# One-hots compare with an iota row held in PSUM, and the second stream scales its rows straight from PSUM

## The chip, the cores and the metric

The kernel runs on one core of a Trainium2 chip. The metric is the device time of one execution in microseconds (us); the time of a version is the median over its runs.

## The reference, cut to what matters

A layer norm of `x` [6250, 256] feeds a graph attention over 200,000 edges and a linear-attention mixer; a second graph attention (131,072 edges, 16 columns) then ranks four experts, whose sum is weighted by the two best. Both graph attentions end in the same form:

```python
e = es[src] + ed[dst];  e = where(e >= 0, e, SLOPE * e)
m = segment_max(e, dst);  ex = exp(e - m[dst])
alpha = ex / segment_sum(ex, dst)[dst]
out = segment_sum(alpha[:, :, None] * z[src], dst)      # 4 heads
```

The first one has rows of 256 + 4 sums (4 heads of 64 columns, and the weights), the second one rows of 16 + 4 sums. In front of the output stands `x + sum over experts of gate * (gelu(xn @ W1 + b1) @ W2 + b2)`.

## The kernel before, in words

Edges are sorted by destination and cut into chunks of 128, one edge per partition. A chunk is summed by one matmul: its scaled rows against a one-hot matrix [128 edges, 128 destinations of the window], which VectorE makes with a `tensor_tensor` `is_equal` of the local destination of each edge (`e.dst`, SBUF, repeated over 128 columns) and the iota row `c.row` (SBUF, repeated over the chunks). The rows of the source nodes are fetched by GpSimd with one indirect DMA per chunk, 128 rows each.

**First stream**, `stream`: 62 bundles of 26 chunks. GpSimd gathers chunk after chunk into `G` (two bundles deep; each gather of bundle j waits until the same chunk of bundle j-2 has been scaled). ScalarE scales 22 chunks of a bundle by the edge weights with four ACTIVATEs each (L1467), VectorE the other 4 (L1622); TensorE multiplies (L1528) into four PSUM buffers; VectorE adds each product to the sums of its window (L1642). `hot` (L1558) makes the one-hots of 13 chunks at a time, twice per bundle, at chunks 5 and 18. Between the chunks the score path of the next bundle (pack, scans, shift, fade) and the mixer's steps are written into each engine's order by hand.

**Second stream**, `edge_stream`: 38 bundles of 32 chunks; `G` is six bundles deep, and the gathers of a bundle wait for the one `scale` (L2335) that frees its slot. Per bundle: PE turns the score rows (`p_row`), VectorE shifts them, ScalarE takes the exponential (L2276), PE turns weights and chunk maxima into one bank (`p_w`, `p_x`), ScalarE copies the weights to SBUF (`W`, L2282) and copies weights and maxima into the extra columns of `ZW` (L2285, L2287, semaphore `joined`); VectorE scales the gathered rows by `W` into `ZW` (L2335, `scaled`); PE waits for both and for the one-hots (L2305, 8 chunks at a time, four per bundle) and multiplies 32 chunks (L2238). Around this the experts' steps are spread, 12 per bundle, in one list: `turn` (transposes 128 normalised rows), `up` (two matmuls of 512 columns, then a Gelu on ScalarE, L2085) and `down` (four matmuls of 256 columns, then an add on VectorE, L2106). Eight of the 12 stand in front of the turning of the weights, four (the late part) behind it. Every `up` waits for the Gelu of the one before, as there is one PSUM buffer. The list repeats every three bundles; the late parts are up, down, up, down twice, and then (in bundles 1, 4, 7, ...) down, turn, up, down.

The orders in which the late part stands, on the three engines:

```python
# ScalarE:  exp; fade(j-1); copy W; two copies to ZW (joined); experts late; copy_states(j-1); spread_marks(j)
# VectorE:  combine(j-1); hot(j,0); hot(j,1); scale(j); experts late; hot(j,2); hot(j,3)
# TensorE:  turn p_w and p_x; experts late; wait scaled, joined; 32 chunks
```

Of the kernel before, what the change touches and what calls it, by code (L numbers as in the profile page):

```python
# [5 lines left out]
ALU = mybir.AluOpType  # L6
# [6 lines left out]
P = 128  # L13
# [122 lines left out]
def bcast(ap, shape):  # L136
    return ap.to_broadcast(shape)
# [1185 lines left out]
def stream(nc, kept, c, sem, d, g, e, x, wqkv, wout, gamma, key_max):  # L1323
# [31 lines left out]
    with ExitStack() as s2:  # L1355
# [26 lines left out]
        p_w, p_f = pq[:, 0, P:P + ROWS], pq[:, 1, ROWS + 2:ROWS + 2 + H]  # L1382
        mix = Mix(nc, s2, c, sem, d, x, wqkv, wout, gamma, key_max)
# [167 lines left out]
        def _(dve):  # L1551
            link = Chain(dve, link_step)

            def hot(piece):
                if piece >= 2:
                    dve.wait_ge(multiplied, (piece - 1) * PIECE)
                cut = slice(piece * PIECE, (piece + 1) * PIECE)
                dve.tensor_tensor(OH[:, piece % 2], bcast(e.dst[:, cut].unsqueeze(2), [P, PIECE, P]),  # L1558
                                  bcast(c.row[:].unsqueeze(1), [P, PIECE, P]), ALU.is_equal).then_inc(onehot, 1)
# [83 lines left out]

            dve.memset(RR[:], -BIG).then_inc(cleared, 1)
# [464 lines left out]
def edge_stream(nc, kept, c, sem, d, g, e, gather, w1, b1, w2, b2):  # L2109
# [11 lines left out]
    ready, link_step, packed, e_turned, shifted, rows_weighed, w_turned, weighed, scaled, joined = (sem(t + n) for n in (  # L2121
        "_ready", "_stream_step", "_scores_packed", "_scores_turned", "_scores_shifted", "_rows_weighed", "_weights_turned",
        "_weighed", "_rows_scaled", "_columns_joined"))
# [5 lines left out]
    with ExitStack() as s2:  # L2129
        def sb(name, shape, dt=F32):  # L2130
            return s2.enter_context(nc.sbuf_tensor(t + name, shape, dt))
# [11 lines left out]
        W = sb("_edge_weights", [P, H, S])  # L2143
# [16 lines left out]
        p_x = p_w[:, P:2 * P]  # L2160
# [54 lines left out]
        def _(pe):  # L2215
            def bundle(j, first):
# [8 lines left out]
                if not first:  # L2225
                    pe.wait_ge(weighed, j)
                    pe.wait_ge(joined, j)
# [20 lines left out]
        def _(act):  # L2248
# [22 lines left out]
            for j in range(NB):  # L2271
                experts.scalar(act, j, 0)
                act.wait_ge(shifted, 2 * (j + 1))
                if j:
                    act.wait_ge(w_turned, j)
                act.activation(WR[:], AR[:], ACT.Exp).then_inc(rows_weighed, 1)  # L2276
                if j:
                    fade(j - 1)
                act.wait_ge(w_turned, j + 1)
                if j:  # L2280
                    act.wait_ge(scaled, j)
                act.copy(W[:].rearrange("p h u -> p (h u)"), p_w[:, 0:P]).then_inc(weighed, 1)  # L2282
                if j:
                    act.wait_ge(multiplied, 4 * j)
                act.copy(ZW[:, :, 0:SUMS].rearrange("p u (h f) -> p u h f", f=F)[:, :, :, E],  # L2285
                         p_w[:, 0:P].rearrange("p (h u) -> p u h", h=H))
                act.copy(ZW[:, :, SUMS:COLS], p_x.rearrange("p (h u) -> p u h", h=H)).then_inc(joined, 1)  # L2287
                experts.scalar(act, j, 1)
                if j:
                    copy_states(j - 1)  # L2290
                spread_marks(j)
# [5 lines left out]
        def _(dve):  # L2297
            link = Chain(dve, link_step)

            def hot(j, q):  # L2300
                piece = j * 4 + q
                if piece >= 2:
                    dve.wait_ge(multiplied, piece - 1)
                cut = slice(piece * PIECE, (piece + 1) * PIECE)
                dve.tensor_tensor(OH[:, q % 2], bcast(e.dst[:, cut].unsqueeze(2), [P, PIECE, P]),  # L2305
                                  bcast(c.row[:].unsqueeze(1), [P, PIECE, P]), ALU.is_equal).then_inc(onehot, 1)
# [23 lines left out]
            def scale(j):  # L2330
                slot = j % GATHERED
                dve.wait_ge(weighed, j + 1)
                if j:
# [3 lines left out]
                                  bcast(W[:].rearrange("p h u -> p u h").unsqueeze(3), [P, S, H, E]), ALU.mult  # L2337
# [37 lines left out]

            link(dve.memset(LOW[:], -BIG))
# [480 lines left out]
```

## Time and profile before

| | |
|---|---|
| median of 3 runs | 6330.85 us (6295.33 to 6339.89) |
| the profiled execution | 6304.36 us, of which the span is 6302.3 us |
| first stream | about 649 to 3236 us of the span |
| second stream | about 3696 to 6112 us |
| TensorE clock granted | 0.676 of full speed over the span |

PE is TensorE (matmuls), PEld its weight loads, DVE VectorE, ACT ScalarE, POOL GpSimd, SP SyncE. In a timeline, a row gives the start in us from the span's start, the busy us, engine, line of the kernel, operation, what it writes and reads, how many instructions are merged (x), and in brackets how long the engine was idle before and what ended that. "remote" and "issue" mean that the view shows no releasing instruction.

### The profile page before, as it was taken

The numbers are of one execution on the slowest core, as the hardware profiler recorded it, in microseconds if no ns is written. First come the engines' busy times: TensorE is split into PE (matmuls) and PEld (weight loads), VectorE is DVE, ScalarE is ACT, GpSimd is POOL, SyncE is SP. The second block draws the span as 40 slices with busy tenths as digits, with TensorE's granted clock in tenths as the row PEclk, the third lists the DMA queues.
The fourth block names the chain that finished last, engine by engine and source line by source line (L and its number), as shares of the span: only waits on it lengthen the run. The fifth ranks groups of instructions, "written<-read, shape, count | busy, mean of one in ns | idle before, by whom it ended". The sixth has DMA issues, their size and how long they took to land. (4 is left out here: it accounts for less than half of the span.)

```text
span 6302.3 us, 59062 instructions
## 1 busy us (share of the span) xinstructions
PE 3506.0 (56%) x14771; PEld 2498.1 (40%) x14771; DVE 2866.5 (45%) x6626; ACT 2142.1 (34%) x7100; POOL 3219.1 (51%) x3144
## 2 busy tenths in 40 slices
PE   5546366666666666665551543555555555455660
PEld 4445244444444444443341432334334333343450
DVE  8746345555556666665563631222222222222336
ACT  4100355555557777775540000111111111121220
POOL 0166666666666666666643664544544534445200
PEclk8655577767677777776665556777667676676765
DMA  3256333333334444433321541111111112453216
GB/s 108 74 159 208 101 93 91 91 91 91 92 98 109 111 110 110 110 107 94 90 76 40 182 146 19 31 24 29 24 26 30 22 27 28 25 32 22 29 34 246
DMA packets 326840, 508.58 MB, mean 81 GB/s; under 512 B 102091, under 2 KB 249218, under 8 KB 314653
## 3 DMA queue, kind: packets, MB, share of 16 engines
q0 software_dynamic: 126320, 232.73, 18.7%
q1 hardware_dynamic: 190334, 266.01, 12.8%
q10 hardware_dynamic: 9900, 6.68, 0.3%
q8 instruction: 99, 1.62, 0.1%
q14 instruction: 187, 1.53, 0.1%
HBM read 425.57 MB, written 79.71 MB: 80 GB/s over the span
## 5 line engine op out<-in xcount | busy, mean ns | idle before, releaser
L1440 POOL DMA_INDIRECT gnn_gathered<-gnn_rows,gnn_src x1612 | 1671.1, 1037 | 900.1 <-issue 434.9
L1929 POOL DMA_INDIRECT ffn_gathered<-ffn_rows,ffn_src x1216 | 1201.2, 988 | 1269.2 <-DVE ffn_scaled L2335 813.1
L1528 PE MATMUL gnn_step_ps<-gnn_scaled,gnn_dst_onehot 128*128 128x260 f32 x3224 | 1284.0, 532 | 742.5 <-ACT gnn_scaled L1467 253.0
L1467 ACT ACTIVATE gnn_scaled<-gnn_gathered,gnn_edge_weights 128x65 f32<-128x65 f32 x5456 | 1384.2, 336 | 708.2 <-remote 351.6
L1528 PEld LDWEIGHTS gnn_step_ps<-gnn_scaled,gnn_dst_onehot 128*128 128x128 f32 x3224 | 730.6, 253 | 1124.7 <-ACT gnn_scaled L1467 366.3
L1642 DVE TENSOR_TENSOR gnn_sums<-gnn_sums,gnn_step_ps 128x260 f32 x1612 | 682.3, 423 | 733.5 <-remote 286.3
L2054 PE MATMUL exp_hidden_ps<-exp_xn_turned,exp_w 128*128 128x512 f32 (+1 forms) x832 | 525.1, 768 | 470.3 <-ACT exp_hidden L2085 291.0
L2238 PE MATMUL ffn_sum_ps<-ffn_scaled,ffn_dst_onehot 128*128 128x24 f32 x2432 | 395.3, 321 | 391.1 <-issue 286.0
L2085 ACT ACTIVATE exp_hidden<-exp_hidden_ps,exp_b 128x512 f32<-128x512 f32 (+1 forms) x208 | 137.8, 662 | 1306.8 <-remote 754.9
L2238 PEld LDWEIGHTS ffn_sum_ps<-ffn_scaled,ffn_dst_onehot 128*128 128x128 f32 x2432 | 394.1, 255 | 397.6 <-issue 287.3
L2054 PEld LDWEIGHTS exp_hidden_ps<-exp_xn_turned,exp_w 128*128 128x128 f32 x832 | 187.7, 250 | 640.1 <-ACT exp_hidden L2085 315.4
L2062 PE MATMUL exp_out_ps<-exp_w,exp_hidden 128*128 128x256 f32 x1568 | 424.5, 419 | 0.0
L2062 PEld LDWEIGHTS exp_out_ps<-exp_w,exp_hidden 128*128 128x128 f32 x1568 | 345.5, 222 | 168.6 <-issue 123.9
L2305 DVE TENSOR_TENSOR ffn_dst_onehot<-ffn_local_dst,iota_row 128x1024 f32<-128x1024 f32 x152 | 182.9, 1224 | 475.2 <-DMA gnn_bundle_ends<-gnn_step_ends 328.9
L2106 DVE TENSOR_TENSOR exp_out<-exp_out_ps,exp_b 128x256 f32<-128x256 f32 x196 | 80.9, 422 | 479.6 <-PE exp_out_ps L2062 354.1
L2074 ACT COPY exp_xn_turned<-exp_turn_ps 128x256 f32<-128x256 f32 x49 | 18.2, 372 | 788.0 <-PE exp_turn_ps L2043 787.2
L1738 POOL DMA_INDIRECT ffn_keys<-edges_sorted,edges_unit_place x192 | 223.8, 1165 | 92.8 <-issue 58.2
L1558 DVE TENSOR_TENSOR gnn_dst_onehot<-gnn_local_dst,iota_row 128x1664 f32<-128x1664 f32 x124 | 233.7, 1885 | 0.1
L2348 DVE TENSOR_SCALAR ffn_missing<-ffn_sum_ps 128x64 f32<-128x64 f32 x76 | 16.8, 221 | 439.6 <-DMA gnn_bundle_ends<-gnn_step_ends 372.0
L2321 DVE TENSOR_TENSOR_SCAN ffn_maximum_until<-ffn_resets_of_rows,ffn_row_ps 128x128 f32<-128x128 f32 x38 | 15.9, 419 | 324.0 <-remote 303.2
L1738 POOL DMA_INDIRECT ffn_keys<-mid_late_keys,mid_late_unit x102 | 109.4, 1073 | 88.1 <-DMA mid_late_unit<-late_unit 57.4
L885 POOL IOTA gnn_step_id_i<- 128x13 int32 x1 | 0.1, 149 | 274.0 <-POOLq L151 274.0
(424 smaller groups left out, 4624.3 us busy)
## 6 DMA issues: line engine op xcount, KB each, us to landing
nn_local_rows_everywhere<-gnn_local_rows SPq DMA_DIRECT2D x52, 1024.0 KB
fn_local_rows_everywhere<-ffn_local_rows SPq DMA_DIRECT2D x40, 1024.0 KB
gnn_gathered<-gnn_rows,gnn_src POOLq DMA_INDIRECT x1612
expert_rows<-exp_out SPq DMA_DIRECT2D x196, 128.0 KB
sum_expert_rows<-expert_rows SPq DMA_DIRECT2D x12, 2048.0 KB, 16.6
ffn_gathered<-ffn_rows,ffn_src POOLq DMA_INDIRECT x1216
ffn_kept_states<-ffn_states SPq DMA_DIRECT2D x38, 384.0 KB
mix_xn_transposed<-xn_transposed SPq DMA_DIRECT2D x98, 128.0 KB
```

Source lines behind the costliest of these rows:

```text
L1440: pool.indirect_dma_start(out=G[:, n, u, :], out_offset=None, in_=d[t + "_rows"], in_offset=bass.IndirectOffsetOnAxis(ap=e.src[:, st:st + ...
L1467: last = act.activation(ZW[:, st % BUF, h * F:(h + 1) * F], G[:, i % 2, u, h * F:(h + 1) * F], ACT.Copy, scale=W[:, i % 2, h, u:u + 1])
L1528: pe.matmul(ps[:, st % BUF, 0:g.row], OH[:, st // PIECE % 2, u % PIECE, :], ZW[:, st % BUF, :], start=True, stop=True).then_inc(multiplied, 1)
L1558: dve.tensor_tensor(OH[:, piece % 2], bcast(e.dst[:, cut].unsqueeze(2), [P, PIECE, P]), bcast(c.row[:].unsqueeze(1), [P, PIECE, P]), ALU.i ...
L1642: dve.tensor_tensor(to, to, ps[:, st % BUF, 0:g.row], ALU.add).then_inc(added, 1)
L1738: pool.indirect_dma_start(out=self.out, out_offset=bass.IndirectOffsetOnAxis(ap=self.unit[:, v:v + 1], axis=0), in_=self.keys[:, v * UNIT: ...
L1929: pool.indirect_dma_start(out=self.out[:, j % GATHERED, u, :], out_offset=None, in_=self.rows, in_offset=bass.IndirectOffsetOnAxis(ap=self ...
L2054: last = pe.matmul(self.PH[:, 0:w], self.W1[:, e, k, q * P:(q + 1) * P], self.XT[:, i % 2, k, 0:w], start=k == 0, stop=k == 1)
L2062: last = pe.matmul(self.PO[:, n % 2, 0:D], self.HT[:, e % 2, h, q * P:(q + 1) * P], self.W2[:, e, h, :], start=h == 0, stop=h == self.HC - 1)
L2085: act.activation(self.HT[:, e % 2, q, 0:w], self.PH[:, 0:w], ACT.Gelu, bias=self.B1[:, e, q:q + 1]).then_inc(self.gelu, 1)
L2238: last = pe.matmul(ps[:, u // HALF, u % HALF * COLS:(u % HALF + 1) * COLS], OH[:, u // PIECE % 2, u % PIECE, :], ZW[:, u, :], start=True, ...
L2305: dve.tensor_tensor(OH[:, q % 2], bcast(e.dst[:, cut].unsqueeze(2), [P, PIECE, P]), bcast(c.row[:].unsqueeze(1), [P, PIECE, P]), ALU.is_eq ...
```

## The change

The iota row is copied once, ahead of each stream, from SBUF into 128 free columns of a PSUM bank (`p_iota`), and both one-hot comparisons read it there instead of from SBUF. In the second stream the SBUF tile `W`, ScalarE's copy into it and the semaphore `weighed` are gone; VectorE's `scale` waits for PE's transposes (`w_turned`) and reads the weights from PSUM. ScalarE, which reads the same bank for its two copies to `ZW`, now waits for `scaled` of the same bundle ahead of them.

```diff
 # stream
+        p_iota = pq[:, 1, 2 * P:3 * P]
...
                 dve.tensor_tensor(OH[:, piece % 2], bcast(e.dst[:, cut].unsqueeze(2), [P, PIECE, P]),
-                                  bcast(c.row[:].unsqueeze(1), [P, PIECE, P]), ALU.is_equal).then_inc(onehot, 1)
+                                  bcast(p_iota.unsqueeze(1), [P, PIECE, P]), ALU.is_equal).then_inc(onehot, 1)
...
+            link(dve.tensor_copy(p_iota, c.row[:]))
 # edge_stream
-        W = sb("_edge_weights", [P, H, S])
...
-        p_x = p_w[:, P:2 * P]
+        p_x, p_iota = p_w[:, P:2 * P], p_row[:, P:2 * P]
...
                 if not first:
-                    pe.wait_ge(weighed, j)
                     pe.wait_ge(joined, j)
...
-                act.wait_ge(w_turned, j + 1)
-                if j:
-                    act.wait_ge(scaled, j)
-                act.copy(W[:].rearrange("p h u -> p (h u)"), p_w[:, 0:P]).then_inc(weighed, 1)
+                act.wait_ge(scaled, j + 1)
                 if j:
                     act.wait_ge(multiplied, 4 * j)
                 act.copy(ZW[:, :, 0:SUMS].rearrange("p u (h f) -> p u h f", f=F)[:, :, :, E],
...
-                                  bcast(c.row[:].unsqueeze(1), [P, PIECE, P]), ALU.is_equal).then_inc(onehot, 1)
+                                  bcast(p_iota.unsqueeze(1), [P, PIECE, P]), ALU.is_equal).then_inc(onehot, 1)
...
-                dve.wait_ge(weighed, j + 1)
+                dve.wait_ge(w_turned, j + 1)
...
-                                  bcast(W[:].rearrange("p h u -> p u h").unsqueeze(3), [P, S, H, E]), ALU.mult
+                                  bcast(p_w[:, 0:P].rearrange("p (h u) -> p u h", h=H).unsqueeze(3), [P, S, H, E]), ALU.mult
...
+            link(dve.tensor_copy(p_iota, c.row[:]))
```

## Rows read from the trace of the kernel before

**Rows 1.** The page, part 5: the two gathers; instructions, busy us, mean ns, idle, releaser.

```profile
L1440 POOL DMA_INDIRECT gnn_gathered<-gnn_rows,gnn_src x1612 | 1671.1, 1037 | 900.1 <-issue 434.9
L1929 POOL DMA_INDIRECT ffn_gathered<-ffn_rows,ffn_src x1216 | 1201.2, 988 | 1269.2 <-DVE ffn_scaled L2335 813.1
```

**Rows 2.** Windows of both streams: length, busy PE, PEld, DVE, ACT, POOL (instructions), clock.

```profile
649.00:3236.00 2587.00, 1632.45 (x5004) 1082.29 (x5004) 1466.94 (x3622) 1584.23 (x5923) 1660.13 (x1601) 0.71 0.36 97
...
3696.00:6112.00 2416.00, 1331.42 (x5041) 945.77 (x5041) 565.56 (x1099) 410.53 (x710) 1062.79 (x1099) 0.70 0.21 28
```

**Rows 3.** POOL's waits in the first stream: total us, times, longest.

```profile
POOL gnn_gathered L1440 <- DVE gnn_scaled L1622: 226.3, 94, 5.9
POOL gnn_gathered L1440 <- ACT gnn_scaled L1467: 202.5, 258, 4.0
```

**Rows 4.** Instructions by tile and line: ns min/median/max, first and last start.

```profile
L1440 POOL DMA_INDIRECT gnn_gathered<-gnn_rows,gnn_src x1612: 940/946/2647, 634.6 to 3183.0; - x180
...
L1642 DVE TENSOR_TENSOR gnn_sums<-gnn_sums,gnn_step_ps x1612: 410/425/427, 680.4 to 3236.9; 128x260 f32 x180
...
L1622 DVE TENSOR_TENSOR gnn_scaled<-gnn_gathered,gnn_edge_weights x248: 402/422/481, 678.5 to 3234.1; 128x260 f32<-128x260 f32 x124
...
L2364 DVE TENSOR_TENSOR ffn_chunk_sums<-ffn_sum_ps,ffn_fades x76: 721/731/740, 3868.8 to 6115.4; 128x320 f32<-128x320 f32 x76
```

**Rows 5.** Timeline of the first stream, around one one-hot instruction.

```profile
1505.48 0.95 POOL L1440 DMA_INDIRECT gnn_gathered<-gnn_rows,gnn_src  x1 [2.61 <-DVE gnn_scaled L1622]
...
1506.46 1.88 DVE L1558 TENSOR_TENSOR gnn_dst_onehot<-gnn_local_dst,iota_row 128x1664 f32<-128x1664 f32 x1
...
1506.73 2.43 POOL L1440 DMA_INDIRECT gnn_gathered<-gnn_rows,gnn_src  x1 [0.30 <-issue]
```

**Rows 6.** Timeline of the first stream, where a bundle ends.

```profile
1515.78 0.60 PE L1528 MATMUL gnn_step_ps<-gnn_scaled,gnn_dst_onehot 128*128 128x260 f32 x2
...
1524.47 0.95 POOL L1440 DMA_INDIRECT gnn_gathered<-gnn_rows,gnn_src  x1 [0.30 <-issue]
...
1528.00 2.02 ACT L1467 ACTIVATE gnn_scaled<-gnn_gathered,gnn_edge_weights 128x65 f32<-128x65 f32 x8 [8.85 <-remote]
...
1529.34 0.95 POOL L1440 DMA_INDIRECT gnn_gathered<-gnn_rows,gnn_src  x1 [3.92 <-ACT gnn_scaled L1467]
```

**Rows 7.** Timeline of the second stream, bundle 18 around its `scale`.

```profile
4992.63 0.33 ACT L2287 COPY ffn_scaled<-ffn_weight_ps 128x128 f32<-128x128 f32 x1
...
4994.06 1.28 ACT L2085 ACT_TABLE_LOAD   x1 [1.10 <-PE exp_hidden_ps L2054]
4995.36 0.69 ACT L2085 ACTIVATE exp_hidden<-exp_hidden_ps,exp_b 128x512 f32<-128x512 f32 x1
...
4996.10 1.98 PE L2054 MATMUL exp_hidden_ps<-exp_xn_turned,exp_w 128*128 128x512 f32 x4 [0.39 <-ACT exp_hidden L2085]
4997.73 0.69 DVE L2335 TENSOR_TENSOR ffn_scaled<-ffn_gathered,ffn_edge_weights 128x512 f32<-128x512 f32 x1
4997.92 1.89 PE L2062 MATMUL exp_out_ps<-exp_w,exp_hidden 128*128 128x256 f32 x8
...
4999.64 6.19 PE L2238 MATMUL ffn_sum_ps<-ffn_scaled,ffn_dst_onehot 128*128 128x24 f32 x48
```

**Rows 8.** Timeline of the second stream, bundle 19, whose `scale` starts at 5061.65.

```profile
5069.67 4.38 PE L2238 MATMUL ffn_sum_ps<-ffn_scaled,ffn_dst_onehot 128*128 128x24 f32 x32
...
5104.14 1.22 DVE L2305 TENSOR_TENSOR ffn_dst_onehot<-ffn_local_dst,iota_row 128x1024 f32<-128x1024 f32 x1 [26.15 <-DMA gnn_bundle_ends<-gnn_step_ends]
```

**Rows 9.** Windows from one `scale` to the next: bundles 18, 19, 20, 33; POOL busy.

```profile
4997.70:5061.60 63.90, 31.00 (x32) 0.71 0.15 32
5061.60:5133.40 71.80, 30.48 (x32) 0.64 0.11 22
5133.40:5196.60 63.20, 30.98 (x32) 0.73 0.13 26
...
5961.40:5997.40 36.00, 0.00 (x0) 0.86 0.10 33
```

More of the change, by code:

```diff
@@ L2120, in edge_stream @@
     resets_in = [sem("%s_resets_in%d" % (t, k)) for k in range(2)]
-    ready, link_step, packed, e_turned, shifted, rows_weighed, w_turned, weighed, scaled, joined = (sem(t + n) for n in (
+    ready, link_step, packed, e_turned, shifted, rows_weighed, w_turned, scaled, joined = (sem(t + n) for n in (
         "_ready", "_stream_step", "_scores_packed", "_scores_turned", "_scores_shifted", "_rows_weighed", "_weights_turned",
-        "_weighed", "_rows_scaled", "_columns_joined"))
+        "_rows_scaled", "_columns_joined"))
     onehot, multiplied, spread, aligned, faded, combined, state_summed, state_kept = (sem(t + n) for n in (
```

## The prediction

> **What bounds the kernel now.** I read the page, then the windows by stage, then who waits for whom, and last the timeline of single bundles. The two streams that the change touches take 2587 and 2416 of the span's 6302 us [rows 2]. In neither is an engine full: the busiest, POOL, has 1660 of 2587 us in the first and 1063 of 2416 in the second [rows 2]. The whole time lies in how POOL's gathers and the other engines hold each other up, so the shares of busy time say little here.
>
> First stream: a gather costs 0.946 us (median) and 0.30 us to the next, and POOL stands only when its run-ahead of two bundles is used up: 226 and 203 us of waits for scaled chunks [rows 3, 4, 5]. The engines in turn stand while POOL runs on. At the end of a bundle PE has a product on record at 1515.78, but ACT, which waits for it, gets on at 1528.00, after 8.85 us idle, and that is 2.6 us behind the end of POOL's last gather (1524.47 + 0.95); 3.92 us after it stopped POOL goes on, released by ACT [rows 6]. So near a bundle's end PE's results come through only once POOL has stopped, and POOL stops only when its run-ahead is gone. I can't name the cause from the trace, but the pattern stands in the timelines of all the bundles of the mixer's first half that I looked at. There, whatever lets POOL reach its stop earlier shortens the bundle.
>
> Second stream: bundles with gathers take 63.9, 71.8 and 63.2 us from `scale` to `scale`, and bundle 33, behind the last gather, takes 36.0 [rows 9]. So a bundle is a burst of 32 gathers, which starts as `scale` frees a slot and lasts 32 x 1.25 = 40 us, during which the others get little done, and then some 22 to 31 us in which they catch up. POOL is idle in that second part (813 us of waits for `scale` [rows 1]). What matters here is how much PE gets done ahead of and early in the burst, and where the burst ends.
>
> **The one-hot itself: nothing.** A `tensor_tensor` with one input in PSUM and 260 elements takes 425 ns, one with both in SBUF 422 [rows 4]; so the 124 + 152 comparisons keep their durations. The table of the page "VectorE: DVE Perf Modes" of the Trainium skill (section on the TRN2 errata) speaks against that: it gives an instruction 58 cycles on top of its elements from SBUF and 120 from PSUM. By it each of the 276 comparisons would be 62 / 0.96 = 65 ns longer, an estimate of 18 us in all. The two medians differ by 3 ns, so the sum goes by them. Two copies of 128 columns are added once: under 1 us.
>
> **The stretch of the gathers in the first stream: -61 us (0 to -146).** The gather that meets the one-hot of 1.88 us takes 2.43 us instead of 0.95 [rows 5]. Over the stream gathers cost 1671.1 - 1612 x 0.946 = 146 us more than their median [rows 1, 4], and the one-hots are the long instructions with two SBUF inputs; I take it that the second SBUF input holds POOL up. The 1612 additions with one input in PSUM run beside 1612 gathers whose median stays at 0.946 [rows 4]. With the iota in PSUM most of the 146 us goes. How much reaches the end? Of the two one-hots of a bundle, the one at chunk 5 stands where POOL soon catches up with its limit anyway, so nothing. The one at chunk 18 lies between POOL's last wait (until 1505.48) and its stop (1525.42), so there POOL stops 2.43 - 0.95 = 1.48 us earlier and PE is let go as much earlier: 24 bundles of the mixer's first half x 1.48 = 36 us. In the other 36 bundles with gathers POOL waits in smaller pieces; I count half of one stretch, 0.7 us each, 25 us. Bounds: all 146, or none if PE gets on just while POOL is held.
>
> **The same in the second stream: -20 us (0 to -23).** 1062.8 us for 1099 gathers [rows 2] is 1062.8 - 1099 x 0.946 = 23 us over that median; only the third and fourth one-hot of a bundle fall into the burst. The engines catch up after the burst's end, so most of it passes on.
>
> **ScalarE's copy to `W`: nothing.** It runs ahead of L2287, which starts at 4992.63, while `scale` starts at 4997.73, behind `combine` and two one-hots on DVE [rows 7]. Dropping the copy shortens nothing on that chain, and `scale` starts when it did. Its 0.69 us for 512 elements could grow: the nearest slow form with a PSUM input is L2364 of `combine`, 731 ns for 320 elements [rows 4], 2.28 ns each; 512 x 2.28 = 1.17 us would be 0.5 us more, x 38 = 19 us. I take 0, as the first input's and the output's forms are unchanged, and keep the 19.
>
> **The new wait of ScalarE: +155 us (0 to +215).** Before, ACT's two copies to `ZW` were done about 4.8 us ahead of `scale`, and behind them came the first Gelu of the late part at 4995.36 [rows 7]. Now ACT stands at `scaled(j)`, and queued behind it are those copies, the late Gelus, the state copies and the spread of marks. PE waits for that Gelu: up at 4996.10, down at 4997.92, and then the 32 chunks at 4999.64, which is 1.9 us after the start of `scale` [rows 7]. The new chain from the start of `scale`: 0.69 (`scale`) + 0.5 (two copies like L2287, 0.33 each if one ends before the next starts) + 1.28 (table for Gelu) + 0.69 (Gelu) + 1.98 (up) + 1.89 (down) = 7.0 us, and some tenths between them [durations: rows 7]. So the chunks start 5 to 5.5 us later in each bundle whose late part is up, down, up, down: two of three. In the third kind (bundle 19) the late part has a transposition that waits for DVE behind `scale` already, the chunks start at 5069.67, 8.0 us after `scale` [rows 8], and ACT is free by then: no change.
>
> What 5 us cost is seen in these two kinds. Bundle 19 with its late start takes 71.8 us, its neighbours 63.9 and 63.2 [rows 9]: its chunks run into the burst, the fourth one-hot waits 26.15 us until a group of eight is done [rows 8], and the rest is left for after the burst. The late kind has other expert steps too, but behind the last gather the kinds don't differ that way (36.0 us for an early one), so I put 7 of the 8 us down to the start. Bundles 2 to 30 of the two early kinds: 20 x 7 = 140 us. The five such bundles behind the last gather: 3 us each of the 5 lost, 15 us. Ends: 0, if PE's lost 5 us are made up in the burst; and 20 x 8.5 + 5 x 5 = 195, with `scale`'s 19 some 215.
>
> **Sum.** -61 - 20 + 155 = +74 us against the profiled execution, 6304 to 6378 us. That execution lies 26 us under the median of the runs (6331), so the median comes to 6405; I say 6400.
>
> **Rivals.**
> The new wait costs nothing (chance 0.2). The burst holds PE up anyway, so a start 5 us later is swallowed in it. For: even the early kinds lose 27 us to the burst, 63.9 against 36.0 [rows 9]. Against: bundle 19. Time: 6331 - 81 = 6250, and down to 6331 - 169 = 6162 if every stretch counts.
>
> The stretches were never on the path (0.2). If PE's results come through just while POOL is held, the time that POOL wins is lost again, and the loss of the second stream stands alone: 6331 + 155 = 6486. For: all engines wait for each other, and POOL waits 429 us in the first stream [rows 3].
>
> Half of the delay (0.15): the late start costs what it is long, less what the burst hides, 20 x 3 + 5 x 3 = 75 us, against 81 of gain: 6325.
>
> The burst becomes tighter without the pauses (0.1). If the pauses by one-hots are what lets PE through early in a burst, the bundle becomes burst plus all of the work, 40 + 36.0 = 76 us against a mean of 66.3 [rows 9]: 31 x 9.7 = 300 us, no gain: about 6630.
>
> The change doesn't do what it says: a comparison with one input in PSUM holds the gathers as before. Then the first two terms are 0 and the time is again 6486; counted with the second rival.
>
> **How the numbers follow.** The forecast has 0.35 (6340 to 6470). The range takes in half of the second rival and the third and most of the first: 6235 to 6520. 1% is 63 us, about what a measurement of this kernel can tell from no change. Slower by over 1% (above 6394): half of the forecast's chance and a little (0.2), the second rival (0.19), the tight burst (0.1): 0.49. Faster by over 1% (below 6268): 0.15 of the first rival and 0.04 of others: 0.19. Within: 0.32.
>
> **What would show it.** In the new profile gathers beside a one-hot take 0.95 us and L1440's mean falls from 1037 ns towards 950; L1558 stays at 1.88 us. In the second stream ACT's L2285 starts behind `scale`'s end, the late Gelu about 2.5 us behind that, and the 32 chunks 7 us after the start of `scale` in every bundle; all bundles with gathers take about 71 us, and the stream some 130 us more than 2416. The first stream gets 60 us shorter than 2587. I am wrong if the two early kinds stay at 63 us, or if the first stream moves by over 100 us either way.

## The result, and the profile after

The changed kernel takes 6750.76 us (median of 10 runs, 6729.91 to 6771.63) beside 6336.55 us of the kernel before (10 runs, 6295.33 to 6380.56): 1.0655 times as long, 95% interval 1.0623 to 1.0688, 414 us slower. The forecast was 6400, the range 6235 to 6520. The sign was right, the size was not.

The profiled execution took 6768.5 us, its span is 6766.7. Here and below the first stream is counted from the first one-hot to the end of the last product, the second one likewise. Windows of both streams after (length, busy PE, PEld, DVE, ACT, POOL, clock, DMA, GB/s), which answer to [rows 2]:

```profile
656.40:3513.50 2857.10, 1604.31 (x5004) 1084.24 (x5004) 1460.44 (x3621) 1579.61 (x5923) 1521.75 (x1600) 0.71 0.33 88
3995.70:6575.80 2580.10, 1329.53 (x5041) 960.28 (x5041) 565.58 (x1100) 403.90 (x672) 1036.71 (x1099) 0.68 0.21 26
```

The spans differ by 6766.7 - 6302.3 = 464 us: 270 in the first stream, 164 in the second, 22 in the node stage between them, whose code is the same, and 8 elsewhere. (The profiled execution of before lies 32 us under its median of 10 runs, that of after 18 us over its own; so 464 us here and 414 by medians.) Work did not grow: in the first stream DVE and ACT are busy within 7 us as long as before, PE 28 us less and POOL 138 us less. All that was added is waiting.

The page after, the two gathers, and POOL's waits in the first stream; they answer to [rows 1] and [rows 3]:

```profile
L1441 POOL DMA_INDIRECT gnn_gathered<-gnn_rows,gnn_src x1612 | 1533.3, 951 | 1316.0 <-ACT gnn_scaled L1468 488.9
L1931 POOL DMA_INDIRECT ffn_gathered<-ffn_rows,ffn_src x1216 | 1166.0, 959 | 1455.0 <-DVE ffn_scaled L2332 966.0
```

```profile
POOL gnn_gathered L1441 <- ACT gnn_scaled L1468: 488.9, 292, 3.8
...
POOL gnn_gathered L1441 <- DVE gnn_scaled L1623: 381.8, 113, 7.5
```

By tile, the gathers of the first stream and the one-hots of the second (ns min/median/max):

```profile
L1441 POOL DMA_INDIRECT gnn_gathered<-gnn_rows,gnn_src x1612: 940/946/1331, 641.2 to 3459.1; - x180
...
L2302 DVE TENSOR_TENSOR ffn_dst_onehot<-ffn_local_dst,ffn_row_ps x152: 1214/1221/1223, 3995.7 to 6569.0; 128x1024 f32<-128x1024 f32 x152
```

The edit does to the gathers just what was forecast: their mean falls from 1037 to 951 ns, the longest from 2647 to 1331 [rows 1, 4]. But POOL's waits for scaled chunks rise from 226 + 203 = 429 us to 871. So POOL has 442 us more of waits and 138 us less of gathering, 304 us net, about the 270 us by which the stream grew.

Timeline after, first stream, around one stop of POOL; it answers to [rows 6]:

```profile
1558.47 1.22 PE L1529 MATMUL gnn_step_ps<-gnn_scaled,gnn_dst_onehot 128*128 128x260 f32 x2
1558.87 0.94 POOL L1441 DMA_INDIRECT gnn_gathered<-gnn_rows,gnn_src  x1 [0.30 <-issue]
...
1562.62 0.94 POOL L1441 DMA_INDIRECT gnn_gathered<-gnn_rows,gnn_src  x1 [0.30 <-issue]
...
1565.63 2.98 ACT L1468 ACTIVATE gnn_scaled<-gnn_gathered,gnn_edge_weights 128x65 f32<-128x65 f32 x12 [7.42 <-remote]
1565.74 0.42 DVE L1643 TENSOR_TENSOR gnn_sums<-gnn_sums,gnn_step_ps 128x260 f32 x1 [8.06 <-remote]
...
1566.97 0.94 POOL L1441 DMA_INDIRECT gnn_gathered<-gnn_rows,gnn_src  x1 [3.41 <-ACT gnn_scaled L1468]
```

DVE has a product on record from 1558.47 on and adds it only at 1565.74; ACT gets on at the same moment, 2.1 us behind the end of POOL's last gather (1563.56). Before, such a hold was seen where a bundle ends [rows 6]. The gather of 2.43 us beside the one-hot [rows 5] was a gap in the same row of gathers, and behind it VectorE went on adding products while POOL gathered. From the timeline before:

```profile
1509.52 0.43 DVE L1642 TENSOR_TENSOR gnn_sums<-gnn_sums,gnn_step_ps 128x260 f32 x1
...
1516.73 0.43 DVE L1642 TENSOR_TENSOR gnn_sums<-gnn_sums,gnn_step_ps 128x260 f32 x1 [1.82 <-PE gnn_step_ps L1528]
```

Now the gathers follow each other without that gap, and VectorE stands once more, 21 us ahead of the stop shown above. From the timeline after:

```profile
1544.66 0.42 DVE L1643 TENSOR_TENSOR gnn_sums<-gnn_sums,gnn_step_ps 128x260 f32 x1 [8.77 <-remote]
```

Counted over the first stream from the two traces, VectorE and ScalarE stand at the same time for over 4 us 30 times before (213 us in all) and 82 times after (553 us). These 340 us cover the 270 by which the stream grew.

Timeline after, second stream, bundle 17, of the same kind as bundle 20, from its `scale` on; it answers to [rows 7]:

```profile
5293.15 0.68 DVE L2332 TENSOR_TENSOR ffn_scaled<-ffn_gathered,ffn_weight_ps 128x512 f32<-128x512 f32 x1
...
5293.86 0.38 ACT L2282 COPY ffn_scaled<-ffn_weight_ps 128x128 f32<-128x128 f32 x1 [6.46 <-DVE ffn_scaled L2332]
...
5294.10 0.94 POOL L1931 DMA_INDIRECT ffn_gathered<-ffn_rows,ffn_src  x1 [35.13 <-DVE ffn_scaled L2332]
5294.37 1.28 ACT L2087 ACT_TABLE_LOAD   x1
...
5295.66 0.69 ACT L2087 ACTIVATE exp_hidden<-exp_hidden_ps,exp_b 128x512 f32<-128x512 f32 x1
...
5296.40 3.78 PE L2056 MATMUL exp_hidden_ps<-exp_xn_turned,exp_w 128*128 128x512 f32 x4 [5.26 <-ACT exp_hidden L2087]
...
5301.96 3.65 PE L2238 MATMUL ffn_sum_ps<-ffn_scaled,ffn_dst_onehot 128*128 128x24 f32 x32
...
5308.58 1.22 DVE L2302 TENSOR_TENSOR ffn_dst_onehot<-ffn_local_dst,ffn_row_ps 128x1024 f32<-128x1024 f32 x1 [5.99 <-DMA gnn_resets<-gnn_run_resets_row]
...
5331.12 1.22 DVE L2302 TENSOR_TENSOR ffn_dst_onehot<-ffn_local_dst,ffn_row_ps 128x1024 f32<-128x1024 f32 x1 [21.32 <-DMA gnn_resets<-gnn_run_resets_row]
```

The chain is the forecast one, link by link, but the 32 chunks start 8.8 us after `scale`, not 7.0: `up` takes 3.78 us where it took 1.98 [rows 7]. TensorE had stood for 5.26 us, and the clock granted behind that is 0.50 (1.2 GHz), where it is 1.00 (2.4 GHz) in the same stretch of bundle 18 before, whose window stands under the one of after:

```profile
5296.40:5300.20 3.80, 3.79 (x5) 1.73 (x6) 0.00 (x0) 0.00 (x0) 2.83 (x3) 0.50 0.12 8
```

```profile
4996.10:4999.80 3.70, 3.70 (x15) 2.54 (x15) 2.65 (x4) 1.34 (x2) 0.94 (x1) 1.00 0.07 23
```

And the fourth one-hot starts 38 us after `scale`. It waits for the second eight of the bundle's chunks (two matmul instructions a chunk, so the x32 of the row at 5301.96); they are on record as done at 5305.61, and it starts at 5331.12, 25.5 us later. (The transfer that the view names as what released it is one that this instruction doesn't wait for in the code.) In the kernel before it came 8.1 us after `scale` in bundle 18:

```profile
5005.86 1.23 DVE L2305 TENSOR_TENSOR ffn_dst_onehot<-ffn_local_dst,iota_row 128x1024 f32<-128x1024 f32 x1 [3.09 <-PE ffn_sum_ps L2238]
```

By kind of bundle (20, 19 and 18 each stand for one), the median delay from `scale` to the fourth one-hot is the plainest measure of the second stream; it is worked out from the starts of both in bundles 3 to 29. Before: 8, 8 and 40 us, the 40 in the kind of bundle 19. After: 39 to 44 us in all three kinds. Before, two kinds of three got their first sixteen chunks through early in the burst. Now none does. Windows from `scale` to `scale` after, bundles 17 to 19, beside [rows 9]:

```profile
5293.10:5360.00 66.90, 36.58 (x139) 26.10 (x139) 15.10 (x31) 10.70 (x17) 30.26 (x32) 0.69 0.13 25
5360.00:5430.30 70.30, 34.14 (x129) 24.79 (x129) 14.90 (x30) 11.08 (x18) 30.18 (x32) 0.68 0.14 29
5430.30:5504.20 73.90, 35.20 (x133) 25.21 (x133) 15.62 (x33) 10.44 (x18) 30.20 (x32) 0.65 0.11 21
```

### The profile page after: what moved, and what is told of

Its sections match the earlier page's. It is cut to its first block and busy times, and to the rows that moved or that the text cites. A ratio compares the mean times of both kernels' runs of the same rounds, so it can differ in the third digit from the quotient of the medians.

```text
span 6766.7 us, 58988 instructions
## 1 busy us (share of the span) xinstructions
PE 3479.2 (51%) x14771; PEld 2514.2 (37%) x14771; DVE 2859.4 (42%) x6628; ACT 2130.3 (31%) x7062; POOL 3047.3 (45%) x3144
## 5 line engine op out<-in xcount | busy, mean ns | idle before, releaser
L1441 POOL DMA_INDIRECT gnn_gathered<-gnn_rows,gnn_src x1612 | 1533.3, 951 | 1316.0 <-ACT gnn_scaled L1468 488.9
L1931 POOL DMA_INDIRECT ffn_gathered<-ffn_rows,ffn_src x1216 | 1166.0, 959 | 1455.0 <-DVE ffn_scaled L2332 966.0
L1529 PEld LDWEIGHTS gnn_step_ps<-gnn_scaled,gnn_dst_onehot 128*128 128x128 f32 x3224 | 751.8, 258 | 1238.8 <-ACT gnn_scaled L1468 478.5
L2238 PE MATMUL ffn_sum_ps<-ffn_scaled,ffn_dst_onehot 128*128 128x24 f32 x2432 | 420.6, 331 | 908.0 <-DVE ffn_dst_onehot L2302 515.8
L2238 PEld LDWEIGHTS ffn_sum_ps<-ffn_scaled,ffn_dst_onehot 128*128 128x128 f32 x2432 | 417.3, 267 | 917.5 <-DVE ffn_dst_onehot L2302 520.7
L2302 DVE TENSOR_TENSOR ffn_dst_onehot<-ffn_local_dst,ffn_row_ps 128x1024 f32<-128x1024 f32 x152 | 182.2, 1219 | 1027.1 <-DMA gnn_resets<-gnn_run_resets_row 882.3
L2056 PE MATMUL exp_hidden_ps<-exp_xn_turned,exp_w 128*128 128x512 f32 (+1 forms) x832 | 507.8, 742 | 169.6 <-ACT exp_hidden L2087 140.5
L1559 DVE TENSOR_TENSOR gnn_dst_onehot<-gnn_local_dst,gnn_score_ps 128x1664 f32<-128x1664 f32 x124 | 233.2, 1881 | 0.1
L1506 PE MATMUL gnn_score_ps<-gnn_line_of_carry,gnn_line_maximum 33*108 33x2 f32 x124 | 30.6, 314 | 330.3 <-DVE gnn_line_maximum L1593 321.1
L1506 PEld LDWEIGHTS gnn_score_ps<-gnn_line_of_carry,gnn_line_maximum 33*108 33x108 f32 x124 | 25.2, 259 | 361.1 <-DVE gnn_line_maximum L1593 350.3
```

Source lines behind the costliest of these rows:

```text
L1441: pool.indirect_dma_start(out=G[:, n, u, :], out_offset=None, in_=d[t + "_rows"], in_offset=bass.IndirectOffsetOnAxis(ap=e.src[:, st:st + ...
L1529: pe.matmul(ps[:, st % BUF, 0:g.row], OH[:, st // PIECE % 2, u % PIECE, :], ZW[:, st % BUF, :], start=True, stop=True).then_inc(multiplied, 1)
L1931: pool.indirect_dma_start(out=self.out[:, j % GATHERED, u, :], out_offset=None, in_=self.rows, in_offset=bass.IndirectOffsetOnAxis(ap=self ...
L2056: last = pe.matmul(self.PH[:, 0:w], self.W1[:, e, k, q * P:(q + 1) * P], self.XT[:, i % 2, k, 0:w], start=k == 0, stop=k == 1)
L2238: last = pe.matmul(ps[:, u // HALF, u % HALF * COLS:(u % HALF + 1) * COLS], OH[:, u // PIECE % 2, u % PIECE, :], ZW[:, u, :], start=True, ...
```

## The experiments

Each ratio is to the kernel before, run on the same chip beside it, with its 95% interval. The lengths of the streams are of the profiled execution; before has 2586.8 and 2416.3 us. The kernel before took 6335 us (median) beside the first four runs, and 6239, 6228 and 6217 us beside the next three, the next three and the last two, in the order below. The ratios don't contain this, but the lengths of streams do, as before was profiled only once: the second stream of the changed kernel, untouched in both, takes 2592.5 us in the run with waits in its first stream and 2527.2 in the one with memsets there. So from the run with memsets on, a difference of lengths to before or after can be off by some 50 to 65 us in a stream.

### The three parts of the change, each by itself

**Iota in PSUM, first stream alone** (the rest as before).

```diff
+        p_iota = pq[:, 1, 2 * P:3 * P]
...
-                                  bcast(c.row[:].unsqueeze(1), [P, PIECE, P]), ALU.is_equal).then_inc(onehot, 1)
+                                  bcast(p_iota.unsqueeze(1), [P, PIECE, P]), ALU.is_equal).then_inc(onehot, 1)
...
+            link(dve.tensor_copy(p_iota, c.row[:]))
```

> The kernel before, with the PSUM iota in the one-hots of the first stream alone. Theory 1 (the pauses that a one-hot with two SBUF inputs forces on POOL's gathers are what lets TensorE's results through, and without them the other engines stand until POOL's run-ahead is used up): the first stream goes from 2587 to about 2860 us, the total is +270 to +300 us (ratio 1.045), the second stream keeps its 2416 us. My forecast's own term: -61 us (0.99). If the first stream's loss needs something of the second part of the change: no difference.

Measured 6611.08 us, ratio 1.040 (1.0328 to 1.0473). Windows of both streams:

```profile
645.10:3510.90 2865.80, 1621.04 (x5004) 1097.12 (x5004) 1459.67 (x3620) 1579.68 (x5923) 1524.44 (x1600) 0.70 0.33 87
3992.70:6423.70 2431.00, 1330.36 (x5041) 951.06 (x5041) 565.50 (x1100) 410.85 (x710) 1059.57 (x1099) 0.69 0.25 28
```

The first stream alone grows by 279 us, as in the whole change; the second stays within 15 us. So the larger half of the loss is the source of one operand of 124 comparisons.

**Iota in PSUM, second stream alone:** the same three lines there.

> The kernel before, with the PSUM iota in the one-hots of the second stream alone. Theory 1: the pauses are missed here too, the second stream goes from 2416 towards 2580 us, +100 to +165 us (1.02). My forecast: its gathers get 20 us shorter and the stream with them, -20 us (0.997).

Measured 6430.25 us, ratio 1.0154 (1.0081 to 1.0226). Windows:

```profile
643.40:3243.30 2599.90, 1623.62 (x5004) 1080.27 (x5004) 1467.62 (x3621) 1583.95 (x5923) 1655.03 (x1600) 0.72 0.36 96
3692.90:6213.10 2520.20, 1313.10 (x5041) 933.13 (x5041) 564.28 (x1100) 410.76 (x710) 1036.82 (x1099) 0.68 0.24 27
```

The second stream is 104 us longer, though its gathers are busy 26 us less. Its chunks still start 1.9 us after `scale` in two kinds of three, as before, and the fourth one-hot comes at 9.5, 45 and 9.5 us (before 8, 40 and 8; kinds of bundles 20, 19 and 18). What grew is the time in which VectorE and ScalarE both stand for over 4 us, from 1140 to 1264 us. No run gave the pauses back with this part alone, so that they are the cause here too is argued, not shown.

**Scaling from PSUM, and ScalarE's wait, alone.**

```diff
-                act.wait_ge(w_turned, j + 1)
-                if j:
-                    act.wait_ge(scaled, j)
-                act.copy(W[:].rearrange("p h u -> p (h u)"), p_w[:, 0:P]).then_inc(weighed, 1)
+                act.wait_ge(scaled, j + 1)
...
-                dve.wait_ge(weighed, j + 1)
+                dve.wait_ge(w_turned, j + 1)
```

> The kernel before, with the weights of the second stream read from PSUM and ScalarE waiting for scaled, one-hots as before. My forecast: 32 chunks start 7 us after scale in every bundle, +155 us (1.025). Theory 1: the delay is swallowed by the burst, 0 to +40 us (1.00), as the loss of the second stream is the missing pauses.

Measured 6492.79 us, ratio 1.0231 (1.0161 to 1.0301): 158 us more by medians, 146 by the ratio. Windows:

```profile
641.90:3246.50 2604.60, 1630.69 (x5004) 1085.93 (x5004) 1466.92 (x3621) 1582.75 (x5923) 1656.11 (x1600) 0.71 0.36 96
3710.60:6298.40 2587.80, 1382.67 (x5041) 979.47 (x5041) 565.63 (x1100) 403.66 (x672) 1059.39 (x1099) 0.67 0.22 26
```

The second stream grows by 171.5 us. From `scale` to `scale`, the kinds of bundles 20, 19 and 18 now have means of 66.4, 72.2 and 73.3 us (before 62.2, 71.4 and 64.6): over bundles 2 to 30 that is 10 x 4.2 + 9 x 0.8 + 10 x 8.7 = 136 us, and five gather-free bundles take 203.2 instead of 169.4 us, 34 more. The kind of bundle 19 is indeed nearly untouched. In the two others the chunks start 8.9 and 9.6 us after `scale` (median) where they started at 1.9, and the fourth one-hot comes at 25 and 46 us instead of 8. The two changes of this stream don't add: 104 + 171 = 275 apart, 164 together. The iota alone doesn't delay the start of the chunks and the wait does, so the two losses are not the same one; why they overlap isn't shown.

### Is it the PSUM operand, or the pauses that it took away?

The iota stays in PSUM in the next two, and GpSimd is paused in another way.

**After, with GpSimd waiting until its gathers have landed** ahead of chunks 5 and 18 of a bundle, first stream.

```diff
+                    if u in (5, 18):
+                        pool.wait_ge(got[n], 16 * (S * (j // 2) + u))
```

> The changed kernel, with two waits per bundle of the first stream in which POOL waits until all its gathers so far have landed (ahead of chunks 5 and 18 of each bundle). Theory 1: pauses by another way bring the engines through again, the first stream falls from 2859 to 2590 us or less, in all -250 us against the changed kernel (about 6500, 1.026 against before). Rival (the one-hots' PSUM reads themselves delay TensorE, by the bank that they share with its score products): POOL only loses 4 us more per bundle, the first stream stays at 2860 or gets longer.

Measured 6529.59 us, ratio 1.030 (1.0213 to 1.0387); the first stream takes 2633.1 us, the second 2592.5. Of the 270 us 224 are back. The rival of this run, that VectorE's reads of PSUM delay TensorE in the bank that they share, would have left the stream at 2860 us.

**After, with five chained memsets on GpSimd** in the same places (`idle` makes each wait for the one before): no wait for another engine or a transfer, but time in which nothing is issued.

```diff
+        IDLE = sb("_idle", [P, 128])
...
+                    if u in (5, 18):
+                        for _ in range(5):
+                            idle(pool.memset(IDLE[:], 0.0))
```

> The changed kernel, with five short memsets on POOL (a tile of 128 x 128 that nobody reads, each waiting for the one before) ahead of chunks 5 and 18 of each bundle of the first stream: about 1.5 us in which POOL issues no gather, without waiting for any to land. Theory 1 (a pause in the issue of gathers is what counts): the first stream falls from 2857 towards 2640 us as with the waits for landings. Rival (only an empty gather queue lets TensorE's results through): it stays near 2857 us, as 1.5 us is less than a gather takes to land.

Measured 6344.58 us, ratio 1.0157 (1.0124 to 1.0191). Window of the first stream, and its timeline around one pause:

```profile
625.80:3220.10 2594.30, 1626.23 (x5004) 1078.42 (x5004) 1464.82 (x3620) 1582.19 (x5923) 1661.15 (x2216) 0.72 0.36 97
```

```profile
1520.82 0.95 POOL L1447 DMA_INDIRECT gnn_gathered<-gnn_rows,gnn_src  x1 [0.30 <-issue]
...
1521.76 1.26 POOL L1442 MEMSET gnn_idle<- 128x128 f32 x5
...
1522.34 0.42 DVE L1649 TENSOR_TENSOR gnn_sums<-gnn_sums,gnn_step_ps 128x260 f32 x1
...
1523.53 0.95 POOL L1447 DMA_INDIRECT gnn_gathered<-gnn_rows,gnn_src  x1 [0.50 <-POOL gnn_idle L1442]
...
1527.80 1.07 ACT L1474 ACTIVATE gnn_scaled<-gnn_gathered,gnn_edge_weights 128x65 f32<-128x65 f32 x4 [0.26 <-PE gnn_step_ps L1535]
1527.91 0.43 DVE L1649 TENSOR_TENSOR gnn_sums<-gnn_sums,gnn_step_ps 128x260 f32 x1 [1.28 <-PE gnn_step_ps L1535]
```

The stream is at 2594 us, with the operand still in PSUM and some 120 pauses of 1.8 us put in (from the end of one gather, 1521.77, to the next, 1523.53). POOL's waits for scaled chunks fall from 871 to 397 us. VectorE and ScalarE stand together for over 4 us 26 times (193 us), where it was 82 times (553 us). GpSimd does more and the stream is shorter. 263 us are back by these lengths, some 50 of which can lie in the later run, and the ratio agrees: 1.0157, where the whole change has 1.0655. The kernel before with the same memsets (below) has a first stream of 2574.4 us, so with them the two kernels are 20 us apart there. The missing pauses account for most of the 270.

### Pauses given to the kernel before

If the pauses are what lets the others through, the kernel before has too few in its second stream.

**Waits for landings:** chunks 5 and 18 in the first stream, every eighth in the second.

```diff
+            if scaled is not None and u and u % 8 == 0:
+                pool.wait_ge(self.got[j % GATHERED], 16 * (SPAN * (j // GATHERED) + u))
```

> The kernel before, with POOL waiting for its gathers to land ahead of chunks 5 and 18 of a bundle in the first stream, and ahead of every eighth chunk of a bundle in the second. Theory 1: further pauses let TensorE's results through earlier; the first stream 2587 to 2450-2560 us, the second, where POOL has some 23 us to spare per bundle, 2416 to 2100-2250 us (ratio 0.93 to 0.97). Rival (the pauses of the one-hots matter only for where they stand, or for VectorE): the burst gets 3 x 2.5 us longer, 31 x 7.5 = 230 us more in the second stream.

Measured 5545.34 us, ratio 0.8892 (0.8863 to 0.8920). Windows of both streams:

```profile
626.50:3167.70 2541.20, 1637.23 (x5004) 1100.62 (x5004) 1469.56 (x3620) 1586.63 (x5923) 1638.03 (x1603) 0.73 0.37 99
3591.80:5329.00 1737.20, 1272.49 (x5041) 914.39 (x5041) 568.60 (x1100) 410.74 (x710) 1115.31 (x1099) 0.76 0.23 39
```

The second stream loses 679 of its 2416 us. The fourth one-hot now comes 7, 12 and 6 us after `scale` in the kinds of bundles 20, 19 and 18.

**More of them.** In the first stream also chunk 0 waits, for the gathers of the bundle before.

```diff
+                    if u in (6, 13, 19):
+                        pool.wait_ge(got[n], 16 * (S * (j // 2) + u))
...
+            if scaled is not None and u and u % 4 == 0:
+                pool.wait_ge(self.got[j % GATHERED], 16 * (SPAN * (j // GATHERED) + u))
```

> The kernel before, with such waits for landings four times a bundle in the first stream (ahead of chunks 0, 6, 13, 19) and ahead of every fourth chunk in the second. Theory 1: the second stream gets shorter again than with a wait at every eighth chunk (below 2150 us) as long as POOL's own time for a bundle, 32 x 1.25 + 7 x 2.5 = 58 us, stays under the period; the first stream is about even with the two waits. Rival as in the run before: 31 x 17 = 540 us more in the second stream.

Measured 5904.84 us, ratio 0.9465 (0.9434 to 0.9497); streams 2632.5 and 2039.7 us.

**Fewer of them.**

```diff
+                    if u in (12,):
+                        pool.wait_ge(got[n], 16 * (S * (j // 2) + u))
...
+            if scaled is not None and u == 16:
+                pool.wait_ge(self.got[j % GATHERED], 16 * (SPAN * (j // GATHERED) + u))
```

> The kernel before, with one wait for landings per bundle: ahead of chunk 12 in the first stream and of chunk 16 in the second. Theory 1, with POOL as the bound of the second stream once its pauses are frequent (1737 us with three waits per bundle, 2040 with seven): fewer waits cost POOL less, but a run of 16 gathers is long enough to hold TensorE again; second stream 1700 to 2050 us. First stream 2520 to 2580.

Measured 5964.22 us, ratio 0.9575 (0.9520 to 0.9629); streams 2574.9 and 2141.5 us. One pause per burst brings two kinds to 48 and 49 us and leaves that of bundle 19 at 75. With three waits per bundle the balance was best of these. With seven, POOL's waits for landings in the second stream add up to 634 us, where three have 229.

**The waits ahead of chunks 5 and 18, and of every eighth, in the changed kernel** (the lines as above):

> The changed kernel, with the waits for landings ahead of chunks 5 and 18 in the first stream and of every eighth chunk in the second, to set beside the kernel before with the same waits (2541 and 1737 us). If the change's own part (one-hots that hold POOL up no longer, ScalarE waiting for scaled) is worth anything once POOL pauses on purpose: second stream below 1737 us. If ScalarE's wait still costs: 1737 + 38 x 5 = 1900 us, unless POOL is the bound, then about 1740. First stream as measured with these waits, about 2630.

Measured 5737.95 us, ratio 0.9207 (0.9176 to 0.9238). Window of the second stream:

```profile
3680.00:5572.90 1892.90, 1329.34 (x5041) 953.49 (x5041) 565.40 (x1100) 403.91 (x672) 1051.76 (x1099) 0.74 0.20 36
```

Against the same waits without the change that is 156 us more, 4.1 per bundle, and near the 1900 us expected if ScalarE's wait still costs. With the pauses given otherwise, what is left of the change in this stream has the size of ScalarE's new wait; no run here parts it from the iota. The first stream takes 2624.0 us, 83 more than the kernel before with the same waits (2541.2), where with memsets the two were 20 apart. What the 83 are isn't shown.

**Memsets instead of waits for landings:** five at chunks 5 and 18 as above, and in the second stream:

```diff
+            if scaled is not None and u % 8 == 4:
+                for _ in range(5):
+                    self.idled.n += 1
+                    pool.memset(self.idle[:], 0.0).then_inc(self.idled.sem, 1)
+                    pool.wait_ge(self.idled.sem, self.idled.n)
```

> The kernel before, with pauses made of five chained memsets on POOL, of about 1.5 to 2.5 us, at chunks 5 and 18 of the first stream and at chunks 4, 12, 20 and 28 of the second: no wait for landings. Theory 1 (the pause in the issue of gathers is what counts): the second stream falls to 1700 to 1850 us as with waits for landings. Rival (it was the emptied queue): it stays above 2300 us.

Measured 5483.36 us, ratio 0.8814 (0.8788 to 0.8840). Window of the second stream, and its timeline from the `scale` of a bundle of bundle 19's kind:

```profile
3619.50:5279.90 1660.40, 1274.99 (x5041) 919.43 (x5041) 568.78 (x1100) 410.82 (x710) 1262.93 (x1785) 0.77 0.23 41
```

```profile
4418.16 0.69 DVE L2348 TENSOR_TENSOR ffn_scaled<-ffn_gathered,ffn_edge_weights 128x512 f32<-128x512 f32 x1
...
4423.72 0.94 POOL L1942 DMA_INDIRECT ffn_gathered<-ffn_rows,ffn_src  x1 [0.30 <-issue]
...
4424.65 1.28 POOL L1940 MEMSET edges_idle<- 128x128 f32 x5
...
4426.16 8.04 PE L2251 MATMUL ffn_sum_ps<-ffn_scaled,ffn_dst_onehot 128*128 128x24 f32 x49
...
4426.19 0.95 POOL L1942 DMA_INDIRECT ffn_gathered<-ffn_rows,ffn_src  x1 [0.27 <-POOL edges_idle L1940]
...
4430.60 1.23 DVE L2318 TENSOR_TENSOR ffn_dst_onehot<-ffn_local_dst,iota_row 128x1024 f32<-128x1024 f32 x1 [1.32 <-issue]
```

The chunks again start 8.0 us after `scale` in this kind, and the fourth one-hot comes at 12.4 us instead of 40, with gathers running beside it. POOL is now nearly the limit: 1099 gathers at 1.25 us and some 137 pauses, each 1.53 - 0.30 = 1.23 us more than the usual gap, make 1542 of 1660 us. The first stream takes 2574.4 us, little under the 2587 of before: there the kernel before already had its pauses.

**Both kinds together:** in the first stream the waits for landings, in the second the memsets.

```diff
+                    if u in (5, 18):
+                        pool.wait_ge(got[n], 16 * (S * (j // 2) + u))
...
+            if scaled is not None and u % 8 == 4:
+                for _ in range(5):
```

> The kernel before, with the better of the two kinds of pause in each stream: in the first, GpSimd waits ahead of chunks 5 and 18 until the gathers so far have landed; in the second, it runs five chained memsets ahead of chunks 4, 12, 20 and 28. Theory (the pauses act in each stream by themselves): the first stream takes 2541 us as with the waits for landings, the second 1660 us as with the memsets, so the run lies 33 us under that with memsets in both, near 5450 us, ratio 0.875. Rival (the gain of one stream hangs on something that the other leaves, or the two kinds of pause are worth the same in the first stream and their difference was chance): the first stream stays at 2574 us and the run at 5483 us, ratio 0.881.

Measured 5466.07 us, ratio 0.8781 (0.8735 to 0.8826); streams 2555.6 and 1674.3 us. That lies between what the theory and its rival gave, and the interval holds both: not settled. It is the fastest version run, 12% under the kernel before, though its interval overlaps with that of the memsets alone.

**Short pauses:** two memsets instead of five.

```diff
+                    if u in (4, 12, 20):
+                        for _ in range(2):
+                            idle(pool.memset(IDLE[:], 0.0))
...
+            if scaled is not None and u % 8 == 4:
+                for _ in range(2):
```

> The kernel before, with short pauses: two chained memsets instead of five, so that GpSimd issues nothing for about 0.9 us instead of 1.5, ahead of chunks 4, 12 and 20 in the first stream and 4, 12, 20 and 28 in the second. Theory (what is held gets through in any gap that is clearly longer than the 0.30 us between two gathers): the second stream stays near 1660 us and the first near 2575, the run near 5490 us, ratio 0.88. Rival (a gap must last about as long as the 1.5 us by which a one-hot stretches a gather, or longer): the short pauses let little through, the second stream goes back towards 2416 us and the first towards 2587, the run near 6250 us, ratio above 0.97. A value between the two says that a share of the pauses is long enough.

Measured 5927.25 us, ratio 0.9512 (0.9465 to 0.9559). Window of the second stream, and POOL around one pause:

```profile
3657.10:5760.90 2103.80, 1354.62 (x5041) 962.80 (x5041) 567.67 (x1100) 410.94 (x710) 1129.09 (x1373) 0.71 0.20 32
```

```profile
4517.40 0.95 POOL L1942 DMA_INDIRECT ffn_gathered<-ffn_rows,ffn_src  x1 [0.30 <-issue]
4518.35 0.48 POOL L1940 MEMSET edges_idle<- 128x128 f32 x2
4519.10 0.95 POOL L1942 DMA_INDIRECT ffn_gathered<-ffn_rows,ffn_src  x1 [0.27 <-issue]
```

Here 0.75 us pass between two gathers instead of 1.53, in the same places: the stream gains 313 us where the longer pause gained 756 (first stream 2590.9 us). So it isn't enough that there are four gaps. Whether the length of each counts or their sum isn't separated: one wait for landings per bundle, nearly 3 us long where POOL's wait is put down to a landing (64.7 us in 22 waits), gained 275 us, close to what four short ones of 0.45 us beyond the usual gap gave.

## Why the prediction was wrong

**The one-hot itself, nothing: right.** 1221 ns (median) in the second stream, where the kernel before has 1225; in the first 1880 beside 1884. The rule of the page "VectorE: DVE Perf Modes" of the Trainium skill (TRN2 errata), by which I had estimated 65 ns more for each, doesn't hold for these forms.

**"The stretch of the gathers in the first stream: -61 us (0 to -146)": this step failed.** Measured: +279 us alone, +270 in the change. Its first half is right: the second SBUF input of VectorE holds up a gather, and with the iota in PSUM that ends. The Trainium skill states such a rule on the page "SBUF — State Buffer" (Who interferes with whom): an instruction of VectorE with both inputs in SBUF contends with a GpSimd instruction that reads SBUF, one with a single SBUF input, outside the two-port performance modes, doesn't; the gathers of this case, 2.43 us beside the one form and at most 1.33 beside the other, agree. The second half is wrong: "so there POOL stops 2.43 - 0.95 = 1.48 us earlier and PE is let go as much earlier". I had read in [rows 6] that PE's results come through when POOL stops, and took the next stop for the only opening. That reading was too strong: the product at 1515.78 that it rests on was added at 1516.73, in the midst of the gathers, and what was held came behind it. The stretched gather was an opening too: 1.48 us more without a new gather, halfway in the run. The runs with pauses show it: waits for landings in place of the stretches bring the stream from 2857 to 2633 us, and five memsets (1.8 us) to 2594. The prediction's own sign of being wrong, a first stream that moves by over 100 us, came. And the bounds, "all 146, or none if PE gets on just while POOL is held", left out a loss: the second rival had that reading too, yet priced it at no gain, though no row excluded that a missed opening costs more than its own length.

**"The same in the second stream: -20 us (0 to -23)": this step failed too,** +104 us alone. That the cause is the same is argued from the first stream. The last rival ("the burst becomes tighter without the pauses", 0.1) had named this mechanism. It priced it for the second stream, at 300 us (measured 104), and at nothing for the first, where most of it arose.

**ScalarE's copy to `W` and `scale` from PSUM, nothing: right.** `scale` takes 0.68 us, beside 0.69.

**"The new wait of ScalarE: +155 us (0 to +215)": right,** 171 us in the stream and 146 to 158 in the whole, measured alone. Inside it three sizes are off: the chunks start 8.8 us after `scale` (bundle 17), not 7.0, and `up` takes 1.8 us more than forecast, at a granted clock of 0.50 after TensorE has stood for 5.26 us; the kind of bundle 18 loses 8.7 us and that of bundle 20 4.2, instead of 7 each; and the gather-free bundles lose 6.8 each instead of 3. That they add up to nearly the forecast is in part luck: 129 us for the two kinds instead of 140, 34 for the gather-free bundles instead of 15.

**The sum:** +74 forecast, +414 measured. The terms measured alone, by medians: +276 (iota, first stream), +95 (iota, second) and +158 (wait), 529 in all, 115 more than the whole change; by the lengths of the second stream 111 of them don't add up there.

## What to carry to other kernels

Where GpSimd issues indirect DMAs back to back and the other engines stand in long, simultaneous waits that end only when it stops, don't price a slower gather by its own length: ask what the gap lets through, and bound the edit below and above zero. In such a kernel a pause every eight gathers is a cheap trial; here about 1.5 us of memsets, or a wait for landings, was worth 11 to 12%, nearly all of it in the second stream. And an engine that is given a wait hands it to everything queued behind it: walk that chain to the next engine, as was done for the one term that came out.

## What the runs showed of the hardware

- While gathers follow each other at 0.30 us, results of TensorE reach VectorE and ScalarE late or not at all for 7 to 8 us in the first stream (idle 7.42 and 8.06 in the timeline after), for over 20 us in a burst of the second (the fourth one-hot starts 25.5 us after the matmuls that it waits for are on record as done). In the first stream they mostly come through 2.2 us (median of the holds after) to 2.6 us (before) after GpSimd's last gather ends.
- A gap in issue is enough; the engine needn't wait for anything to land. Of two lengths in the same four places of a burst, 0.75 us gained 313 us of the second stream and 1.53 us gained 756. Waits for landings work as well, but cost more each (119 of them 271.9 us in the first stream, 2.3 us each):

```profile
POOL gnn_gathered L1442 <- DMA gnn_gathered<-gnn_rows,gnn_src: 271.9, 119, 5.1
```

- What holds the results isn't shown: the engines' own instructions are as long as ever, and no run separated the possible causes (the completion signal of TensorE, or something that the descriptors of the gathers keep busy).
- The node stage between the streams, with the same code in all kernels, took 460 us before, 482 after and with the iota in PSUM in the first stream alone, 450 and 464 with one of the other two parts, and 422 to 445 in the runs with pauses (all but one of them beside the faster runs of before). I have no explanation, and no verdict above rests on it.
